# Reordering sums, evacuations and reloads around the block-product stage of a transformer layer

### What does this kernel compute?

```python
x = layernorm(x + attn_block(x))       # pre-LN causal attention (16 heads, RoPE), then a GELU MLP 1024-4096-1024
# FFN with quantized activations and ternary weights:
#   act_quant: round(x * 127 / max|row|), weight_quant: round(w / mean|w|) clipped to -1, 0, 1
h = silu(bitlinear(x, w_gate)) * bitlinear(x, w_up)
x = layernorm(x + bitlinear(h, w_down))
```

### Which lines change?

The sums of block 0 (`d_sums(0)`) and its transposes come before evacuation 14. GpSimd's first 32 weight pieces are placed behind the two stores of evacuations 12 to 14, and its second to fifth groups are gated six to fourteen quads later or reordered. Evacuation 15's later two steps move from quads 1 and 2 to quads 4 and 6. In the last pass `norm` of block p-1 goes ahead of the quantizations of block p+1, and the reloads of h for block p+1 all go behind the eight transposes of block p.

```diff
@@ order of VectorE in the quads
+        if kind == "d" and p and p < 6:
+            o += [("norm", p - 1)]
         if kind == "d" and p < 7:
             if p < 6:
                 o += [("hs", p, 1)]
             o += [("q", p + 1, c) for c in range(4)]
...
-            if p and p < 7:
-                if p < 6:
-                    o += [("norm", p - 1)]
             if p < 7:
                 o += [("q", p + 1, c) for c in range(4, 8)]
...
-        if n == 1:
+        if n == 4:
             o += [("max15", 0)]
-        if n == 2:
+        if n == 6:
             o += [("quant15", 0)]
@@ dve_prog (d_sums itself is moved up unchanged)
             elif kind == "evac" and i < 15:
+                if i == 14:
+                    d_sums(0)
                 c_evac(i)
...
-        d_sums(0)
@@ sp_prog
             elif kind == "evac" and i + 1 < NT:
+                if i == 14:
+                    sp.wait_ge(c_w1, 128)
+                    d_turn_x(0)
                 c_load_x01(i + 1)
...
         sp.wait_ge(q_3, 96)
-        d_turn_x(0)
         sp.wait_ge(c_w2, 16)
...
-            if m == 1:
+            if m == 5:
                 wp_load()
...
-            if p < 7:
-                load_h(p + 1, range(4))
             for c in (range(4, 8) if p < 7 else (6, 7, 4, 5)):
                 d_turn_h(p, c)
             if p < 7:
-                load_h(p + 1, range(4, 8))
+                load_h(p + 1, range(8))
@@ pool_prog
-            elif kind == "evac" and i in (13, 14):
-                add_first(10 * i - 126, 10 * i - 116)
-            elif kind == "evac" and i == 15:
-                add_first(24, 32)
...
                 g.dma_start(out=rows(scr_x2, i), in_=s_x01[i % 2][:]).then_inc(x2_st[i % 2], 16)
+                if 12 <= i < 15:
+                    lo = 8 * (i - 12) + 4
+                    add_first(lo, lo + 4)
                 g.wait_ge(c_q, i + 1)
                 g.dma_start(out=rows(scr_xq, i), in_=s_xqc[:]).then_inc(xq_st, 16)
+                if 12 <= i < 15:
+                    add_first(lo + 4, lo + 8 if i < 14 else 32)
...
         for i in range(8):
-            g.wait_ge(q_x1, i + 1)
+            g.wait_ge(q_x1, i + 7)
             add_rows(s_w[1][i // 4], 0, i % 4)
         g.wait_ge(wp_ld, 64)
         for i in range(8):
-            g.wait_ge(q_x1, i + 9)
+            g.wait_ge(q_x1, i + 15)
             add_rows(s_wd, 4 * (i // 4), i % 4)
...
```

More of the change, by code:

```diff
@@ L939, in d_p1 @@
                 if p == 0:
-                    pe.wait_ge(w_sum.sem, 128)
+                    pe.wait_ge(w_sum.sem, 160)
             elif kind == "g":
@@ L944, in d_p1 @@
                     if j:
-                        pe.wait_ge(w_sum.sem, (0, 64, 160, 192)[j])
+                        pe.wait_ge(w_sum.sem, (0, 64, 128, 192)[j])
                 if j == 0:
@@ L1257, in c_ternary, with d_sums @@
                             saturate=False).then_inc(q_3, 1)
+        def d_sums(p):
+            v.wait_ge(xt_ld[p % 2], 32 * (p // 2 + 1))
+            xb = s_xb[p]
+            b = [xb[:, i * 512:(i + 1) * 512] for i in range(7)]
+            dv.inc(v.tensor_add(b[4], b[2], b[3]))
+            chained(v.tensor_sub(b[2], b[0], b[2]))
+            chained(v.tensor_sub(b[5], b[3], b[2]))
+            v.tensor_sub(b[6], b[1], b[5]).then_inc(xb_rdy, 1)
         def c_evac(t):
@@ L1818, in c_load_x01, with d_turn_x @@
             sp.dma_start(out=s_x01[t % 2][:], in_=rows(scr_x01, t)).then_inc(r_ld[t % 2], 16)
+        def d_turn_x(p):
+            if p >= 2:
+                sp.wait_ge(xb_rdy, p - 1)
+            for i in range(2):
+                t = 2 * p + i
+                sp.wait_ge(xq_st, 16 * (t + 1))
+                sp.dma_start(out=s_xb[p][:, 1024 * i:1024 * i + 1024].rearrange("p (k n) -> p k n", k=8),
+                             in_=rows(scr_xq, t), transpose=True).then_inc(xt_ld[p % 2], 16)
         sp.wait_ge(wm_red, WM_B)
@@ L2083, in pool_prog @@
         for i in range(8):
-            g.wait_ge(q_x1, i + 9)
+            g.wait_ge(q_x1, i + 15)
             add_rows(s_wd, 4 * (i // 4), i % 4)
-        for i in range(8):
-            g.wait_ge(q_x1, i + 17)
-            add_rows(s_wd, 8 + 4 * (i // 4), i % 4)
         g.wait_ge(w_ld[0], 64)
@@ L2092, in pool_prog @@
             add_rows(s_w[0][i // 4], 0, i % 4)
+        for i in range(8):
+            g.wait_ge(q_x1, i + 31)
+            add_rows(s_wd, 8 + 4 * (i // 4), i % 4)
         g.wait_ge(w_ld[1], 64)
         for i in range(8):
-            g.wait_ge(q_x1, 36 + i)
+            g.wait_ge(q_x1, i + 39)
             add_rows(s_w[1][i // 4], 0, i % 4)
```

### What does the profiler show before the change?

How to read it: one execution, slowest core, us unless ns; L and a number is a source line. 1 busy time by engine, 2 the same in 40 slices (tenths; PEclk the granted TensorE clock), 3 DMA queues, 4 the chain that set the end, 5 groups by cost and what they waited for, 6 DMA issues and landing times.

```text
span 1815.8 us, 29716 instructions; the slowest of 8 cores (1766.3 to 1815.8 us)
## 1 busy us (share of the span) xinstructions
PE 1551.9 (85%) x9132; PEld 710.5 (39%) x9132; DVE 1167.7 (64%) x1822; ACT 792.7 (44%) x1116; POOL 458.0 (25%) x547
## 2 busy tenths in 40 slices
PE   4799978888888989998999957999999777778846
PEld 2344433444444434443444423444444333333322
DVE  5567855666545848688888657876666564556635
ACT  3456656799998222501303104444554432333320
POOL 2000023322222111111222275778371000111101
PEclk9899989999999999998999979999999988898979
DMA  9748785654576587874776734842322868776672
GB/s 191 189 147 254 209 203 154 171 182 162 148 188 180 172 258 259 289 237 172 246 234 196 255 92 140 251 160 82 126 95 96 214 180 182 142 159 164 159 136 82
DMA packets 183356, 324.85 MB, mean 179 GB/s; under 512 B 96537, under 2 KB 113049, under 8 KB 180770
## 3 DMA queue, kind: packets, MB, share of 16 engines
q1 hardware_dynamic: 161522, 241.14, 45.9%
q0 software_dynamic: 16688, 67.12, 14.7%
q10 hardware_dynamic: 4992, 14.68, 2.5%
HBM read 242.92 MB, written 84.17 MB: 180 GB/s over the span
## 4 chain that ended last, share of the span: by engine, by line
PE 34%; DVE 25%; DMA 19%; issue 11%; ACT 5%; SPq 3%; POOL 2%; DVEq 1%; ACTq 0%; POOLq 0%
PE p_y L925 10%; PE p_x L925 6%; PE p_z L925 5%; ACT b_pt L1562 4%; PE p_ac L754 3%; PE p_st L727 2%; DMA c_wst<-wdt 2%; DVE c_wst L1252 2%; DVE c_wst L1253 2%; DMA c_wst<-wut 2%; DMA f_y<-scr_x 2%; DMA out<-f_y 2%; PE p_h L837 2%; DMA a_wst<-wgt 2%; SPq L1886 2%
## 5 line engine op out<-in xcount | busy, mean ns | idle before, releaser
L1562 ACT ACTIVATE b_pt<-p_st,a_bneg 128x1024 bf16<-128x1024 f32 (+1 forms) x288 | 286.4, 1073 | 45.6 <-PE p_st L727 42.9
L837 PE MATMUL p_h<-c_xn2t,c_w1b 128*128 128x512 bf16 x1024 | 228.7, 384 | 15.2 <-DVE g_wcol L1245 9.0
L905 PE MATMUL p_mlp<-c_w2b,c_h1t 128*128 128x512 bf16 x1024 | 223.6, 379 | 0.0
L1594 ACT ACTIVATE c_h1t<-p_h,c_cols 128x512 bf16<-128x512 f32 x128 | 87.8, 687 | 282.7 <-PE p_h L837 278.6
L925 PE MATMUL p_y<-d_wd,f_hqt 128*128 128x512 fp8e4 x384 | 98.2, 415 | 91.0 <-ACT p_y L1629 51.0
L837 PEld LDWEIGHTS p_h<-c_xn2t,c_w1b 128*128 128x128 bf16 x1024 | 100.7, 99 | 138.6 <-issue 23.8
L1629 ACT ACTIVATE p_y<-p_x 128x512 f32<-128x512 f32 x72 | 41.9, 582 | 248.0 <-PE p_x L925 245.1
L905 PEld LDWEIGHTS p_mlp<-c_w2b,c_h1t 128*128 128x128 bf16 x1024 | 100.2, 98 | 120.8
L754 PE MATMUL p_ac<-a_KV,b_pt 128*128 128x65 bf16 x2176 | 122.4, 196 | 16.3 <-DVE b_an L1136 13.5
L1999 POOL TENSOR_TENSOR b_pt<-b_pt,a_mask 128x256 bf16<-128x256 bf16 (+1 forms) x96 | 83.2, 869 | 193.1 <-ACT b_pt L1562 189.4
L659 PE MATMUL p_hj<-a_xnt,a_wqkv 128*128 128x512 bf16 x512 | 122.1, 395 | 9.0 <-ACT a_xnt L1515 4.5
(11 more groups left out here) (239 smaller groups left out, 2759.6 us busy)
## 6 DMA issues: line engine op xcount, KB each, us to landing
scr_h<-d_ht SPq DMA_DIRECT2D x48, 512.0 KB, 2.7
f_hs<-scr_h SPq DMA_DIRECT2D x48, 512.0 KB, 7.8
a_wst<-wgt SPq DMA_DIRECT2D x32, 512.0 KB, 5.3
a_wst<-wut SPq DMA_DIRECT2D x32, 512.0 KB, 5.7
c_wst<-wgt SPq DMA_DIRECT2D x32, 512.0 KB, 6.7
c_wst<-wut SPq DMA_DIRECT2D x32, 512.0 KB, 5.4
c_wst<-wdt SPq DMA_DIRECT2D x32, 512.0 KB, 5.0
scr_w<-c_wq POOLq DMA_DIRECT2D x96, 128.0 KB, 5.1
```

Of the source, the lines that this page charges most:

```text
L837: mm = pe.matmul(p_h[n % 2][:], s_w1b[:, w0:w0 + 128], s_xn2t[:].rearrange("p (q k n) -> p q k n", q=4, k=8)[:, :, k, :], start=(k == 0), ...
L905: mm = pe.matmul(p_mlp[t % 3][:, h2 * 512:(h2 + 1) * 512], s_h1t[:, ic * 512 + qs * 128:ic * 512 + (qs + 1) * 128], s_w2b[:, ic * DM + h2 ...
L1562: a.activation(s_pt[n % 4][:].rearrange("p (s q) -> p s q", s=2)[:, :, lo:512], p_st[n % 2][:].rearrange("p (s q) -> p s q", s=2)[:, :, lo ...
L1594: a.activation(s_h1t[:, ic * 512:(ic + 1) * 512], p_h[n % 2][:], AF.Gelu, bias=s_b1c[:, ic:ic + 1]).then_inc(c_gel, 1)
```

### How fast was the old version?

| what | before |
|---|---|
| time, median of 3 runs (lowest, highest) | 1812.44 us (1804.4, 1873.98) |
| profiled execution: its own time, span | 1817.42 us, 1815.8 us |
| spans of the 8 cores | 1766.3 to 1815.8 us |
| busy PE, DVE, ACT, POOL, share of the span | 85%, 64%, 44%, 25% |
| PE busy from 1067 to 1087 us (the last MLP product ends at 1067.4) | 0.66 of 20 us |
| PE busy from 1135 to 1420 us (first three passes) | 280.27 of 285 us |
| PE busy from 1500 to 1713 us (last pass) | 161.38 of 213 us |
| PE busy from 1713 to 1752 us | 15.73 of 39 us |
| PE waiting for DVE L1347, 1495 to 1715 us | 36.9 us in 4 waits |

### Faster or slower?

The kernel now needs 3.1% less time.

| what | before | after |
|---|---|---|
| time, median of 4 runs each (lowest to highest) | 1843.21 us (1804.4 to 1907.27) | 1751.47 us (1748.31 to 1755.26) |
| profiled execution: its own time, span | 1817.42 us, 1815.8 us | 1755.26 us, 1753.7 us |
| spans of the 8 cores | 1766.3 to 1815.8 us | 1729.4 to 1753.7 us |
| busy PE, DVE, ACT, POOL, share of the span | 85%, 64%, 44%, 25% | 89%, 67%, 45%, 26% |

The ratio of the times is 0.9686, 95% interval 0.9629 to 0.9743: 3.1% faster. The forecast was 1760 us.

The account below looks back on a forecast made before the run. The prediction took TensorE's waits in two places, the passage from MLP to block products and the last pass, as the loss to cut. 15 + 26.5 + 10, about 52 us off 1812, gave 1760 us, between 1735 and 1787.

Parts of the forecast that it names:

- The step that failed: Last pass: norm of pass p-1 moved 6.63 us earlier frees the y tiles sooner; four such waits make 26.5 us.
- The reloads' term: Last pass: reloads of h behind the transposes shorten TensorE's waits at the sixth block and pass start, 10 us in all.
- That the store would no longer share the DMA engines: Last pass: the y tiles' store no longer shares the DMA engines with four reloads of h; no separate size given.
- The risk named for a slower result: Reloads of h arrive late for the next pass's quantization, 10 us in each of seven passes, giving about 1856 us.
- The passage's term: MLP to block products: first product directly behind the last MLP product, ending a 19.34 us wait; 15 us gained.
- the 4 us that were to be given back for the second block: Behind the passage: some 4 us of its gain lost again while the second block's transposes are awaited.

### Why was the prediction right in the sum and wrong in the parts?

The kernel went from 1804.4 and 1812.44 us, the two executions that count in the ratio, to a median of 1751.47 us, a ratio of 0.9686 (0.9629 to 0.9743). The forecast was 1760 us, from three terms off 1812: 15 us at the passage from the MLP to the block products, 26.5 us from an earlier norm in the last pass, 10 us from the reloads of h behind the transposes. Direction and sum held, but the sum by luck: on a mean core 36.5 us were forecast for the last pass and 26.4 measured, 15 us for the passage and 25.4 measured, and the two errors cancel. Of the terms, the norm's did not hold beside the reloads', and the other two were too small.

**The main cause**, on the slowest cores above all, is the end of a collision of transfers in the last pass. This pass became 26.4 us shorter, of 49.2 us won on a mean core, and 44.9 of 70.7 us on core 6, the slowest before; the passage from the MLP to the block products gave a mean core 25.4 us. Before, the reloads of h were issued at the same time as the store of the finished y tiles, and the reload of x2 into these tiles followed in their midst. On core 6 the store then took 8.3 us and the reload 11.7 us (medians; over the cores 6.8 to 8.3 and 6.6 to 11.7), VectorE stood before the y tile, and TensorE behind VectorE. With the passage's part of the change alone in place, the last pass took 316.3 us (mean of the cores), of which TensorE waited 18.1 us for VectorE. The reloads' move alone, with VectorE's order as before, ended that wait and brought the pass to 289.0 us, with the store at 4.1 to 4.6 and the reload at 5.4 to 6.9 us. That is 27.3 us by itself, more than the 18.3 us that both moves have together. The other 8.1 us of the 26.4 lie between the kernel before (324.4 us) and the passage alone, in one execution of each, and their cause stays open.

The Trainium skill says under "DMA: Bandwidth & Descriptors", section "Issuing engines are not separate DMA queues", that transfers from SyncE, ScalarE and GpSimd all run on the same 16 DMA engines and interleave. The trace agrees: the store is GpSimd's, the reloads of h are SyncE's, and the store takes about half as long without them (4.1 to 4.6 us against 7.0 to 8.2). That the two collide in time is shown; no run here separates the DMA engines from the memory behind them.

**The step that failed: that the norm, moved 6.63 us earlier, wins this time at four waits, 26.5 us.** The earlier norm works alone: it lets the store start ahead of the reloads of h, and the last pass goes from 316.3 to 302.4 us, 13.9 us and not 26.5. But both moves cure the same wait. With the reloads out of the way TensorE no longer waited for VectorE even with the norm in its old place (VectorE itself waited 5.1 to 14.1 us for y tiles in the whole pass, against 38.2 to 63.1 with neither move), so there was nothing left to gain. The norm's price, for which the prediction had no term, then showed: it takes 1.53 us of VectorE ahead of the quantizations of the next block, and in the blocks looked at TensorE's wait for ScalarE rose from 2.94 to 4.48 us, over the whole pass from 33.0 to 41.1 us. Putting the norm back shortened the last pass by 9.0 us, to 289.0. By these traces the norm's move is a loss in the whole change that the others cover. In the time of the slowest core this does not show (ratios 0.9694, 0.9586 to 0.9801, and 0.9686, 0.9629 to 0.9743); the rows of the last pass show it on every core, in one execution of each kernel.

**The reloads' term of 10 us was mis-sized.** It counted only the transposes at two blocks, and that part came near: there TensorE's waits show as waits for ScalarE, and with the reloads' move alone they fell by 7.5 us (on core 0 from 12.1 to 8.3 us at the start of the pass and from 10.2 to 9.2 at the sixth block; at the blocks between they stay at 2.9 to 3.0). That the store would no longer share the DMA engines was said, but given no time; it is the larger part, the 18.1 us of TensorE's wait for VectorE. The risk named for a slower result, h arriving late for the next block, shows only in part: VectorE waited 3.6 to 6.8 us for h in the last pass, depending on the core, and the chain of waits after holds two long reloads of h, one of 8.85 us for the second block of the pass and one of 13.71 us for the last.

**The passage's term was mis-sized too: 15 us forecast, 25.4 us measured**, 19 us of gap and 6.4 us in the three passes behind it. Of the 4 us that were to be given back for the second block, 0.8 to 2.0 us came, as TensorE's wait for its sums, but 2.6 us had stood there before; the quads behind the gap ran quicker. What carried it:
- With the sums of the first block back behind evacuation 14 alone, the gap is 5.8 us.
- With GpSimd's weight pieces back ahead of the roots alone, the gap is 3.2 us and the three passes are 7.5 us longer.
- With evacuation 15 back in quads 1 and 2 alone, nothing is lost (gap 0, three passes 346.1 us against 347.0); a wait only moves from the fifth block to the second.

So here also either cure closes most of the gap of 18.9 us, and the pieces' place gives the quads behind it. The late gates of GpSimd's further groups were not tried alone.

**The slowest cores gained most.** On a mean core the kernel won 49.2 us, on cores 6 and 7, the slowest before, 70.7 us (1815.8 to 1745.1) and 76.8 us (1814.7 to 1737.9). The forecast was read from core 6. In the last pass TensorE waited 14.0 to 36.9 us for VectorE before, depending on the core, and the pass took 309.5 to 345.0 us; without that wait the cores lie within 5 us of each other (296.2 to 301.0), and the time, which is that of the slowest, falls by more than the mean.

### What carries over to other kernels?

Two changes that shorten the same wait do not add: ask of each what is left of the wait once the other is in, and what each costs by itself. A step moved ahead on a busy engine charges its own length to all that stands behind it, here 1.53 us per block, whether it still gains anything or not. Where a transfer on the chain collides with one that has time, move the one that has time: here it cost 3.6 to 6.8 us of VectorE's waiting for h in the last pass, and on eight cores it also took most of the spread out of that pass (307.3 to 330.9 us without it, 286.1 to 293.5 with it), and the spread sets the slowest.

### What did the runs show of the hardware?

A VectorE sum of two f16 tiles takes 0.42 us alone. Where GpSimd's weight pieces started right beside it, it took 4.62 to 4.67 us, and with the pieces back ahead of the roots 6.72 to 6.74 us, on all eight cores: close to the four or six pieces of 1.06 us each that lay in its time, so it waited for the whole run of pieces and not for one. The sum right behind it, where it too had a piece beside it, took 1.13 us, about one piece; no run here shows what decides between the two. The Trainium skill, "SBUF — State Buffer", section "Who interferes with whom", says that a VectorE instruction with two SBUF inputs contends with a GpSimd instruction that reads SBUF, and calls the port pair that they share an exclusive lock. The trace agrees on the contention; the wait that it shows is longer than one instruction. By the recorded starts the sum was first (1058.33 us against 1058.46 in the changed kernel), and still it was the one that waited, though the profile's spans on GpSimd are rough. Evacuation instructions with one SBUF input kept their times: the statistics took 0.69 us beside the pieces and without them.

After the gap of 19.34 us TensorE ran its first products at a granted clock of 0.50, its 1.2 GHz level, for 3.46 us: the first four took 1.86 us. Behind the MLP without a gap the first four took 1.03 us, at a granted clock of 1.00, the 2.4 GHz level.
